# Head mixture phase: two row tiles per turn of the loop instead of one

## What was changed

For every two row tiles, TensorE's stream becomes both score products, both value products, and then the four turns (eight transposes for each tile, sixteen in all) with the pieces of other work at their old places behind each turn. VectorE takes the two maxima of both tiles one behind the other at the first place of the group. ScalarE does three of the four exponentials ahead of the first tile's two copies, and the fourth between the first and the second tile's copies. The amount of work, the buffers and the banks stay as they are.

```diff
 # ScalarE
-                    for a in range(STEPS):
-                        i, hh = a // 2, a % 2
-                        if a == STEPS - 1 and not (kind == "first" and p == 0):
+                    ahead = p + 1 < PAIRS or kind != "last"
+                    place["pair"] = np_
+
+                    def moves(i, hh):
+                        if i == T - 1 and hh == 1 and not (kind == "first" and p == 0):
                             pair_att(g - 1)
                         take_turned(g, i, hh)
-                        name, n = use_at(p * STEPS + a, kind, b)
+                        name, n = use_at(p * STEPS + 2 * i + hh, kind, b)
                         if name:
                             run_use(name, batch_of(name, b), n)
-                        if p + 1 < PAIRS or kind != "last":
-                            place["pair"] = np_
+
+                    def exp_ahead(i, hh):
+                        if ahead:
                             exp(nb * PAIRS + np_, i, hh, not (kind == "first" and p == 0))
+
+                    for i in range(0, T, 2):
+                        exp_ahead(i, 0)
+                        exp_ahead(i, 1)
+                        exp_ahead(i + 1, 0)
+                        moves(i, 0)
+                        moves(i, 1)
+                        exp_ahead(i + 1, 1)
+                        moves(i + 1, 0)
+                        moves(i + 1, 1)
 # TensorE
-                    for i in range(T):
-                        if p + 1 < PAIRS or kind != "last":
-                            scores(nb * PAIRS + np_, np_, i, k_taken, True)
-                        if p:
-                            attend(b, g - 1, p - 1, i, not (kind == "first" and p == 1))
-                        elif kind != "first":
-                            attend(b - 1, g - 1, PAIRS - 1, i, True)
-                        for hh in range(2):
-                            turn(g, p, i, hh, started)
-                            name, n = use_at(p * STEPS + 2 * i + hh, kind, b)
-                            if name:
-                                run_use(name, batch_of(name, b), n)
+                    for i0 in range(0, T, 2):
+                        for i in (i0, i0 + 1):
+                            if p + 1 < PAIRS or kind != "last":
+                                scores(nb * PAIRS + np_, np_, i, k_taken, True)
+                        for i in (i0, i0 + 1):
+                            if p:
+                                attend(b, g - 1, p - 1, i, not (kind == "first" and p == 1))
+                            elif kind != "first":
+                                attend(b - 1, g - 1, PAIRS - 1, i, True)
+                        for i in (i0, i0 + 1):
+                            for hh in range(2):
+                                turn(g, p, i, hh, started)
+                                name, n = use_at(p * STEPS + 2 * i + hh, kind, b)
+                                if name:
+                                    run_use(name, batch_of(name, b), n)
 # VectorE
-                    if a % 2 == 0 and (p + 1 < PAIRS or kind != "last"):
+                    if a % 4 == 0 and (p + 1 < PAIRS or kind != "last"):
                         pair_max(nb * PAIRS + np_, np_, a // 2)
+                        pair_max(nb * PAIRS + np_, np_, a // 2 + 1)
```

## What the kernel has to compute

```python
q = (x @ Wq).reshape(b, t, h, dh).transpose(0, 2, 1, 3)
k = (x @ Wk).reshape(b, t, h, dh).transpose(0, 2, 1, 3)
wv = _topk_mask(gl_v, SEL) * jax.nn.sigmoid(gl_v)
xv = jnp.einsum('btd,edk->btek', x, Wv)
v = jnp.einsum('bthe,btek->bhtk', wv, xv)
scores = jnp.einsum('bhid,bhjd->bhij', q * scale, k)
probs = jax.nn.softmax(scores, axis=-1)
attn = jnp.einsum('bhij,bhjd->bihd', probs, v)
out = jnp.einsum('bthe,bthk,ekd->btd', mask_o, attn, Wo)
```

## Baseline

| | before |
|---|---|
| time, median of 3 runs | 2400.14 us |
| lowest and highest run | 2400.13 and 2400.24 us |
| profiled execution: its own time | 2401.62 us |
| profiled execution: span | 2399.9 us |
| PE, matmul, busy over the span | 2083.9 us, 87% |
| DVE busy over the span | 1780.1 us, 74% |
| ACT busy over the span | 1487.9 us, 62% |
| POOL busy over the span | 1162.5 us, 48% |

### One profiled run, no edit

The page is one execution under the profiler, slowest core; times in us unless marked ns, Lnnn a source line. Parts: engine busy times, 40 slices in busy tenths (PEclk is TensorE's granted clock), DMA queues, the critical chain, the costliest instruction groups (busy, mean ns, idle before and its releaser), DMA issues. The chain is left out here.

```text
span 2399.9 us, 50125 instructions
## 1 busy us (share of the span) xinstructions
PE 2083.9 (87%) x16657; PEld 1055.7 (44%) x16657; DVE 1780.1 (74%) x3193; ACT 1487.9 (62%) x3219; POOL 1162.5 (48%) x1241
## 2 busy tenths in 40 slices
PE   6999978999999999999999999737998998998648
PEld 3666643444444444444444444323444444444233
DVE  6788755877778787887878877648887887887273
ACT  5777635666666666666666766504776776776421
POOL 5455424577555676555765556033444444544320
PEclk9999977999999999999999999958999999999768
DMA  2000000000000000000000000012121212121152
GB/s 80 2 2 2 2 16 0 1 1 0 0 0 0 0 0 0 0 0 0 0 0 0 0 1 1 1 36 60 52 66 47 63 51 59 54 54 38 50 217 88
DMA packets 67559, 62.46 MB, mean 26 GB/s; under 512 B 9089, under 2 KB 58882, under 8 KB 67362
## 3 DMA queue, kind: packets, MB, share of 16 engines
q1 hardware_dynamic: 67362, 59.95, 8.4%
HBM read 42.36 MB, written 17.56 MB: 25 GB/s over the span
## 5 line engine op out<-in xcount | busy, mean ns | idle before, releaser
L775 ACT ACTIVATE b_probT<-banks 128x512 f32<-128x512 f32 x512 | 306.2, 598 | 320.3 <-PE banks L864 319.9
L728 POOL TENSOR_TENSOR b_vprod<-b_xvg,b_wv 128x2560 f32<-128x2560 f32 x62 | 277.7, 4480 | 451.4 <-DVE b_wv L983 448.9
L1657 DVE TENSOR_REDUCE c_nmax<-banks 128x2 f32<-128x1024 f32 (+3 forms) x512 | 403.8, 818 | 120.7 <-PE banks L1534 111.9
L954 DVE TENSOR_REDUCE b_nmax<-banks 128x2 f32<-128x1024 f32 x256 | 312.5, 1221 | 194.1 <-PE banks L854 188.9
L764 ACT ACTIVATE b_prob<-banks,b_nmax 128x512 f32<-128x512 f32 x512 | 352.5, 689 | 20.0 <-DVE b_nmax L954 19.0
L1379 POOL TENSOR_SCALAR_AFFINE_SELECT c_ex<-c_ex 128x256 f32<-128x256 f32 x512 | 201.9, 406 | 331.6 <-ACT c_ex L1447 219.7
L864 PEld LDWEIGHTS banks<-ident,b_prob 128*128 128x128 f32 x2048 | 228.8, 141 | 262.0 <-issue 186.6
L1447 ACT ACTIVATE c_ex<-banks 128x512 f32<-128x512 f32 x512 | 277.4, 594 | 85.9 <-PE banks L1549 83.0
L864 PE MATMUL banks<-ident,b_prob 128*128 128x128 f32 x2048 | 312.6, 280 | 6.8 <-ACT b_prob L764 2.3
L875 PE MATMUL banks<-b_probT,b_v 128*64 128x512 f32 x1024 | 275.5, 616 | 29.3 <-issue 19.9
L854 PE MATMUL banks<-b_k,b_q 64*128 64x512 f32 x1024 | 294.0, 652 | 2.9 <-ACT b_prob L764 2.2
(11 more groups left out here) (257 smaller groups left out, 3623.6 us busy)
## 6 DMA issues: line engine op xcount, KB each, us to landing
d_w<-in_L_ffn_w SPq DMA_DIRECT2D x16, 1024.0 KB, 14.6
c_stack<-c_parts SPq DMA_DIRECT2D x192, 64.0 KB, 2.0
c_k<-c_stack SPq DMA_DIRECT2D x128, 96.0 KB
c_q<-c_stack SPq DMA_DIRECT2D x64, 96.0 KB
x<-in_L_attn_x SPq DMA_DIRECT2D x16, 256.0 KB, 2.9
out<-x SPq DMA_DIRECT2D x16, 256.0 KB, 3.2
c_q<-c_shifts SPq DMA_DIRECT2D x64, 12.0 KB
c_shifts<-c_cparts SPq DMA_DIRECT2D x32, 24.0 KB
```

Of the source, the lines that this page charges most:

```text
L728: own.only(nc.gpsimd.tensor_tensor(vprod[:, :, :, :], xvg[:, i, 0:VC].rearrange("p (a e k) -> p a e k", a=1, e=E).to_broadcast([P, H, E, DH]),
L775: nc.scalar.activation(probT[:, hh, i, :], PS[:, TURN + hh, :], ACT.Copy).then_inc(turned_taken, 1)
L954: nc.vector.tensor_reduce(nmax[:, pr % 2, i, :], PS[:, 2 * (i % 2):2 * (i % 2) + 2, :], AX.X, ALU.max, negate=True).then_inc(max_ready, 1)
L1657: last = nc.vector.tensor_reduce(nmax[:, hf, t, hh:hh + 2], PS[:, buf:buf + 2, c0:c0 + (t + 1) * P], AX.X, ALU.max, negate=True)
```

## Forecast, written ahead of the run

TensorE, busy 1076 of 1160 us, was taken to bound the rewritten loop. From 2400 us, about 50 us of saved TensorE work came off and 30 us of waits came back: 2380 us, range 2340 to 2425.

## Measured

Slower: a run takes 3.0% more time than it did.

The changed kernel takes 2473.11 us (median of 6 runs, 2470.98 to 2477.81) against 2400.19 us for the kernel before in the same comparison. The ratio is 1.0304 with a 95% interval of 1.029 to 1.0317: it is slower by 3%, 73 us. The profiled execution has a span of 2470.7 us, 70.8 us more than before. Nearly all of the difference lies in the rewritten loop, which ends with the last turned probabilities at about 1616 us instead of 1544 us and starts at the same place.

The account below looks back on a forecast made before the run.

Parts of the forecast that it names:

- Joining like operations saves TensorE about 50 us: In the rewritten loop: one more join of either kind per two-tile group, 0.34 us or 44 us, plus some 8 us at turns.
- The waits that come back cost 2 us per sequence, 30 us in all: In the rewritten loop: TensorE waits for late results, perhaps 2 us net per sequence, or 30 us over 16.
- a chain of 4.7 us against 4.8 us of TensorE's work: From first score product on: two maxima, three exponentials, first copy take roughly 4.7 us; TensorE has about 4.8 before third turn.
- VectorE will be late by 1 to 2 us at two of four places: VectorE's 2.9 us product pairs await transposes, two of four pairs' behind the third turn; next maxima 1 to 2 us late.
- TensorE's other idle time stays the same: In the rewritten loop: TensorE's existing 84 us of idle time stays about the same apart from the added waits.
- The clock stays at 1.00: In the rewritten loop: TensorE's granted clock was 1.00 before the change; the forecast gave no term for a clock change.
- The strongest way to the other side: Late maxima hold up exponentials and ScalarE's copies behind them, over 4 us per sequence, ending near 2425 us; chance 0.28 slower.

## Looking back

### Why the prediction was wrong

The forecast was 2380 us, in a range of 2340 to 2425 us and with a chance of 0.62 for faster. The kernel took 2473 us, 73 us more than before.

The main cause: within one group of two tiles, TensorE now needs results of a chain that starts in the same group, two score products, two maxima, three exponentials, then the copies out of PSUM, and VectorE's maxima are long and late in it. The number that shows it: with each maximum taken over 64 of its 512 columns, under 0.3 us instead of 1.22 us, the old order took 2371.75 us and the new one 2371.70 us. The 73 us between the two orders are gone, within some 6 us. Short maxima also lighten VectorE, from 58.4 to 47.5 us busy per sequence, so these runs do not part the length of the maxima from VectorE's lateness with them. What stays open is how the 73 us divide between the two. Nor do short maxima bring the forecast gain: the grouping then saves TensorE 3.6 us of busy time per sequence and still costs 2.6 us of idle time, and what is left is lost at the start of the loop and in a few stretches at the low clock.

**Joining like operations saves TensorE about 50 us.** Right in its mechanism and somewhat small. Two score products went from 2 x 1.06 to 1.92 us and two value products from 2 x 1.01 to 1.86 us, 2.9 us per sequence over eight groups or 46 us over 16, where 44 us were forecast. In all the busy time fell by 4.2 us per sequence once the slow clock is taken out, 67 us over 16. The Trainium skill, on the page "TensorEngine Tiling (Array Packing)", section "Key Properties", says that changing the tiling mode drains the engine. The trace agrees: the score products use 64 rows, the value products 64 columns and the turns the full array, and each change of kind avoided saved 0.15 to 0.20 us.

**The waits that come back cost 2 us per sequence, 30 us in all.** This is the step that failed. TensorE's waits rose by 7.1 us per sequence, 114 us over 16. The prediction looked at the third turn of a group and asked whether the copy of the first would be ready. That wait stayed small, 0.30 us per sequence. It overlooked the other copies in ScalarE's stream. ScalarE empties the shared bank too, in the same order, and every second projection needs it back: it waited 4.79 us per sequence instead of 1.32, and the output product 2.74 instead of 0.30 us. The prediction set a chain of 4.7 us against 4.8 us of TensorE's work, about what two score products, two value products and two turns take (1.92 + 1.86 + 1.0); the pieces of work in the shared bank, which stand between the turns, had no place in that account, and they were the first thing that the exponentials held up.

**VectorE will be late by 1 to 2 us at two of four places.** Right in kind, too small and at too few places. The transposes of three of the four pairs stand behind the third turn, not of two. Behind their products the maxima began 2.1 to 2.5 us after the group's first score product, 1.0 to 1.4 us later than they could, since that product takes 1.06 us. At two places that the prediction did not name they were later still. In the group with the first pair of projections VectorE was still at the comparisons that pick the experts; the maxima began 3.45 us after the first score product, and the key projection there waited longest, 2.2 us. In another group they began 3.6 us after it, because a layer-norm operation on 128x4 numbers took 4.36 us instead of 0.17. With that operation moved behind the maxima the kernel took 2464.90 us, 8 us less.

**TensorE's other idle time stays the same.** It did not. Between two uses of the shared bank, a score and a value product (2.07 us) had covered VectorE's products; the grouping took them away from there, and the transpose of the layer norm's output waited 1.90 us per sequence. That part belongs to TensorE's grouping itself: it stood at 2.15 us with the exponentials in their old order, too, and at 1.39 us with short maxima.

**The clock stays at 1.00.** The prediction took this over from the loop before without saying so. After the change TensorE fell to 1.2 GHz for about 3.4 us in nearly every sequence, behind waits of 1.9 and 2.2 us that it had not had, at a cost of 1.7 us, 27 us over 16. With short maxima these waits shrank and the slow stretches were gone from nearly all sequences. So the account over 16 sequences is 67 us saved, 114 us of waits and 27 us of clock, together 74 us.

**The strongest way to the other side** was the right story: late maxima hold up exponentials and the copies behind them. Its price of over 4 us per sequence, ending near 2425 us, was too low, and its chance with it: waits and clock together cost 8.8 us per sequence.

Nor was the new order on ScalarE a blunder that could be undone. TensorE's grouping with ScalarE and VectorE in their old orders took 2583 us: the score products, 9.68 us per sequence in all, then wait for the last exponential of the group before to free its banks. With the first copy ahead of the exponentials it took 2508 us. Grouping needs the four score banks free at once at the start of a group and the copies soon after; ScalarE cannot serve both. Of the three orders on ScalarE that were run with this grouping and paired maxima, the one of the change was the best, and it still lost 3%.

### What to carry to other kernels

Joining like matmuls gives a saving that can be read off a trace beforehand, but it also takes out the work that stood between a result and its use. Before grouping, follow for every PSUM bank who empties it and what that engine does just ahead in the new order; the small shared bank is as binding as the large ones. An added wait of an engine that is busy for 93% of the loop costs in full, and its clock may fall as well.

### What the runs showed of the hardware

A tiny VectorE operation can take as long as a GpSimd one. VectorE and GpSimd in the kernel after:

```profile
1047.74 4.48 POOL L728 TENSOR_TENSOR b_vprod<-b_xvg,b_wv 128x2560 f32<-128x2560 f32 x1
1047.89 4.36 DVE L58 TENSOR_SCALAR b_var_eps<-b_mv 128x4 f32<-128x4 f32 x1
...
1052.17 2.34 DVE L970 TENSOR_REDUCE b_nmax<-banks 128x2 f32<-128x1024 f32 x2
```

The operation on 128x4 numbers started 0.15 us behind GpSimd's product and ended with it, at 1052.2 us; at other times it takes 0.17 us. The maxima behind it started 3.6 us after their scores' first matmul. The Trainium skill, on the page "SBUF — State Buffer", section "Who interferes with whom", says that `tensor_scalar`, which this operation is, can run in a mode with two ports, in which VectorE and GpSimd contend: whichever issues first has the shared ports for its whole instruction, and the other is blocked. The trace agrees in the order and in the length: GpSimd's product began first, and the small operation ended with it. No run here shows in which mode the operation ran. A change on one pair of engines can so shift two others against each other. This operation was not held up in the middle of the loop before the change; there it was one on 128x40 numbers, which took 2.51 us instead of 0.20 at 1083.6 us and ended with a product of GpSimd's of 4.48 us.

TensorE's clock fell from 2.4 to 1.2 GHz for about 3.4 us at a time (granted 0.81 between 1109 and 1118 us), in the middle of the loop once per 78.51 us sequence and each time at the same place in it. In the sequence shown TensorE had waited 1.90 us at 1091.8 and 2.20 us at 1110.2 before it fell, with work in between. The length of a single wait does not decide it: the longest of a sequence, 2.74 us before the output product at 1135.2, was not followed by a fall (granted 1.00 between 1118 and 1190 us). In the middle of the loop before the change, where no single wait in a sequence was over 0.8 us, it did not fall.
